# Reordering the weight preparation of a fused cross-attention and FP4 feed-forward kernel on eight cores

### Which function is being tuned?

```python
xn = layernorm(x)                                   # x: (32, 64, 512)
q = xn @ Wq     # 32 heads of 128;  k = ctx @ Wk, v = ctx @ Wv: 8 heads of 128
q, k = rope(q), rope(k)
s = where(mask == 0, -1e9, q @ k.T / sqrt(128))     # each k, v head serves four q heads
x = x + softmax(s) @ v @ Wo                         # Wo: (4096, 512)
packed, scales = quantize_to_mxfp4(kernel, 32)      # blocks of 32 along the rows, 512 x 512
x = x + layernorm(x) @ dequantize(packed, scales) + bias
```

### What does the change do?

The raw output weights get a ring of their own (four tiles) that a transfer may refill as soon as the low part is made, where before it waited for the output product; the ring of their high and low parts shrinks from six tiles to four, so that the cast now waits for the product two groups back. The ring of split query tiles grows from two to three. The number of split query tiles stays ten. Value weights use two buffers instead of four. On ScalarE the casts of a step (two output tiles, two query tiles) stand ahead of the exponentials. On VectorE the quantisation's two passes over the whole FFN kernel become passes over each quarter, each quarter is done in two portions at different places of a step, the scale reduction moves behind the scores of group 1, the low part of the normalised input goes to the front, and no output tile's low part is left to VectorE. On GpSimd the low parts stand ahead of the rotations' additions. The load of the FFN kernel is issued somewhat later.

```diff
 Q_SPLIT = 6
-O_RING = 6
+SPLIT_RING = 3
+O_RAW = 4
+O_RING = 4
 K_RING = 4
...
 SCALES = 6
-WHOLE = 2
-ROUND = 4
+ROUND = 6
 PREDECESSOR = 1.0 - 2.0 ** -24
 SMALL = 2.0 ** -22
-OUT_LOW_BY_VECTOR = (0, 1)
+OUT_LOW_BY_VECTOR = ()
...
             def load_v(p):
-                sp.dma_start(VW[:, p], wv[p]).then_inc(d_v[p], 16)
+                if p >= 2:
+                    sp.wait_ge(e_v, p - 1)
+                sp.dma_start(VW[:, p % 2], wv[p]).then_inc(d_v[p], 16)
             def load_o(j):
-                if j >= O_RING:
-                    sp.wait_ge(e_o, 2 * ((j - O_RING) // 2) + 2)
-                sp.dma_start(OR[:, j % O_RING], wo[j]).then_inc(d_o[j % O_RING], 16)
+                if j >= O_RAW:
+                    by_vector = j - O_RAW in OUT_LOW_BY_VECTOR
+                    sp.wait_ge(v_ol if by_vector else g_ol, j - O_RAW + 1 - (0 if by_vector else len(OUT_LOW_BY_VECTOR)))
+                sp.dma_start(OR[:, j % O_RAW], wo[j]).then_inc(d_o[j % O_RAW], 16)
...
             load_k(3)
-            sp.dma_start(fk[:, :, :], fkT).then_inc(d_fk, 16)
             load_q(6)
             load_o(2)
             load_o(3)
             load_q(7)
+            sp.dma_start(fk[:, :, :], fkT).then_inc(d_fk, 16)
             load_v(2)
             load_k(4)
             load_q(8)
+            load_k(5)
+            load_q(9)
             load_o(4)
             sp.dma_start(bias[:, :], fbias).then_inc(d_bias, 16)
-            load_k(5)
-            load_q(9)
             load_q(10)
...
                 r = j % O_RING
-                act.wait_ge(d_o[r], 16 * (j // O_RING) + 16)
-                act.copy(OH[:, r], OR[:, r]).then_inc(a_oh, 1)
+                act.wait_ge(d_o[j % O_RAW], 16 * (j // O_RAW) + 16)
+                if j >= O_RING:
+                    act.wait_ge(e_o, 2 * ((j - O_RING) // 2) + 2)
+                act.copy(OH[:, r], OR[:, j % O_RAW]).then_inc(a_oh, 1)
...
                 act.wait_ge(d_q[i % Q_RING], 16 * (i // Q_RING) + 16)
-                if i >= Q_SPLIT + 2:
-                    act.wait_ge(e_q, i - 1)
-                act.copy(QH[:, i % 2], QW[:, i % Q_RING]).then_inc(a_qh, 1)
+                if i >= Q_SPLIT + SPLIT_RING:
+                    act.wait_ge(e_q, i - SPLIT_RING + 1)
+                act.copy(QH[:, i % SPLIT_RING], QW[:, i % Q_RING]).then_inc(a_qh, 1)
...
             x_copy(1)
+            x_high()
             values_high(0)
             rope(0)
             rope(1)
-            x_high()
-
+            o_high(0)
+            o_high(1)
             exponentials(0)
-            o_high(0)
+            q_high(6)
             probs_high(0)
-            o_high(1)
+            o_high(2)
+            o_high(3)
             values_high(1)
             out_high(0)
-            q_high(6)
+            q_high(7)
             exponentials(1)
-            o_high(2)
-            q_high(7)
             probs_high(1)
-            o_high(3)
             out_high(1)
             for g in range(3, GROUPS - 1):
                 m = g - 1
-                exponentials(m)
-                q_high(2 * g + 2)
                 o_high(2 * m)
                 o_high(2 * m + 1)
+                q_high(2 * g + 2)
+                q_high(2 * g + 3)
+                exponentials(m)
                 probs_high(m)
-                q_high(2 * g + 3)
                 if v_pair(g):
...
                 dve.wait_ge(a_oh, j + 1)
-                dve.tensor_tensor(OL[:, r], OR[:, r], OH[:, r].bitcast(F32), ALU.subtract).then_inc(v_ol, 1)
+                dve.tensor_tensor(OL[:, r], OR[:, j % O_RAW], OH[:, r].bitcast(F32), ALU.subtract).then_inc(v_ol, 1)
             def round_tile(i, step):
-                raw, c = fk[:, i], grid[:, i % 2]
+                raw, c = fk[:, i], pV[:, 0, :]
                 blocks = lambda v: v.rearrange("p (b k) -> p b k", k=32)
                 if step == 0:
-                    return dve.tensor_scalar(c.bitcast(U32), raw.bitcast(U32), 0x7F800000, 0x00400000,
+                    return dve.tensor_scalar(raw, raw, PREDECESSOR, None, ALU.mult)
+                if step == 1:
+                    return dve.tensor_scalar(raw.bitcast(U32), raw.bitcast(U32), 1, None, ALU.bitwise_or)
+                if step == 2:
+                    return dve.tensor_scalar(grid[:, :].bitcast(U32), raw.bitcast(U32), 0x7F800000, 0x00400000,
                                              ALU.bitwise_and, ALU.bitwise_or)
-                if step == 1:
+                if step == 3:
                     each = least[:, 16 * i:16 * i + 16].unsqueeze(2).broadcast_to([128, 16, 32])
-                    return dve.tensor_tensor(blocks(c), blocks(c), each, ALU.max)
-                if step == 2:
+                    return dve.tensor_tensor(blocks(c), blocks(grid[:, :]), each, ALU.max)
+                if step == 4:
                     return dve.scalar_tensor_tensor(raw, raw, SMALL, c, ALU.mult, ALU.add)
...
                     op = dve.tensor_tensor(least[:, :], power[:, :], amax[:, :], ALU.mult)
-                elif n == 6:
-                    op = dve.tensor_scalar(fk[:, :, :], fk[:, :, :], PREDECESSOR, None, ALU.mult)
-                elif n == 7:
-                    op = dve.tensor_scalar(fk[:, :, :].bitcast(U32), fk[:, :, :].bitcast(U32), 1, None,
-                                           ALU.bitwise_or)
                 else:
-                    op = round_tile(*divmod(n - SCALES - WHOLE, ROUND))
+                    op = round_tile(*divmod(n - SCALES, ROUND))
                 op.then_inc(v_qz, 1)
...
             normalise(1)
+            x_low()
             values_low(0)
...
             key_cos(1)
             dve.wait_ge(d_mask, 16)
             dve.tensor_scalar(mk[:, :], raw_mask[:, :], 0.0, None, ALU.is_equal).then_inc(v_mk, 1)
-            x_low()
             query_cos(2)
             query_cos(3)
             mask_and_maximum(0)
-            quantise_some(0, 6)
             query_cos(4)
+            probabilities(0)
             key_cos(2)
-            probabilities(0)
             query_cos(5)
             probs_low(0)
-            o_low(0)
-            o_low(1)
             values_low(1)
             mask_and_maximum(1)
             out_low(0)
-            quantise_some(6, 8)
+            quantise(0)
+            probabilities(1)
             key_cos(3)
-            probabilities(1)
+            quantise_some(1, SCALES + 3)
             probs_low(1)
             out_low(1)
             for g in range(3, GROUPS + 1):
                 m = g - 1
+                tile = SCALES + ROUND * (m - 2)
                 if g < GROUPS:
                     query_cos(2 * g)
                 mask_and_maximum(m)
                 if g == GROUPS:
                     out_low(m - 1)
                 if m - 2 < FFN_TILES:
-                    quantise_some(SCALES + WHOLE + ROUND * (m - 2), SCALES + WHOLE + ROUND * (m - 1))
+                    dve.wait_ge(v_al, m)
+                    quantise_some(tile + 3, tile + ROUND)
                 if g == GROUPS - 1:
                     query_cos(2 * g + 1)
                 probabilities(m)
...
                     key_cos(g + 1)
+                if m - 1 < FFN_TILES:
+                    quantise_some(tile + ROUND, tile + ROUND + 3)
                 if g == GROUPS:
...
             turn_q(2)
+            turn_k(1)
             turn_q(3)
-            turn_k(1)
+            o_low(0)
+            o_low(1)
             turn_q(4)
             turn_k(2)
+            q_low(6)
             turn_q(5)
-            q_low(6)
             o_low(2)
             o_low(3)
             turn_k(3)
             q_low(7)
             for g in range(3, GROUPS):
+                o_low(2 * g - 2)
+                if g + 1 < GROUPS:
+                    q_low(2 * g + 2)
                 turn_q(2 * g)
-                o_low(2 * g - 2)
-                turn_q(2 * g + 1)
-                if g + 1 < GROUPS:
-                    turn_k(g + 1)
-                    q_low(2 * g + 2)
+                if g == GROUPS - 1:
+                    turn_q(2 * g + 1)
                 o_low(2 * g - 1)
                 if g + 1 < GROUPS:
                     q_low(2 * g + 3)
+                    turn_q(2 * g + 1)
+                if g + 1 < GROUPS:
+                    turn_k(g + 1)
             o_low(14)
```

More of the change, by code:

```diff
@@ L97, in sem @@
             return ctx.enter_context(nc.semaphore(name))
-        with ExitStack() as loads:
-            OR = loads.enter_context(nc.sbuf_tensor("OR", [128, O_RING, 2, EMB], F32))
+        OR = sb("OR", [128, O_RAW, 2, EMB], F32)
         OL = sb("OL", [128, O_RING, 2, EMB], F32R)
@@ L107, in build @@
         QW, KW = sb("QW", [128, Q_RING, KC, 256], F32), sb("KW", [128, K_RING, KC, 128], F32)
-        QH, QL = sb("QH", [128, 2, KC, 256], F32R), sb("QL", [128, 2, KC, 256], F32R)
-        VW = sb("VW", [128, VPAIRS, KC, 256], F32)
+        QH, QL = sb("QH", [128, SPLIT_RING, KC, 256], F32R), sb("QL", [128, SPLIT_RING, KC, 256], F32R)
+        VW = sb("VW", [128, 2, KC, 256], F32)
```

(14 more changed lines are left out.)

### What does the profiler show before the change?

How to read it: one execution, slowest core, us unless ns; L and a number is a source line. 1 busy time by engine, 2 the same in 40 slices (tenths; PEclk the granted TensorE clock), 3 DMA queues, 4 the chain that set the end, 5 groups by cost and what they waited for, 6 DMA issues and landing times.

```text
span 176.5 us, 2837 instructions; the slowest of 8 cores (174.3 to 176.5 us)
## 1 busy us (share of the span) xinstructions
PE 165.7 (94%) x1086; PEld 146.2 (83%) x1086; DVE 110.4 (63%) x187; ACT 66.3 (38%) x189; POOL 90.2 (51%) x60
## 2 busy tenths in 40 slices
PE   7789999999999699999999799999998999999983
PEld 7768888987797598988997699889896996888963
DVE  0700199899989459824887278806983466366763
ACT  2110220061359325903094309512492233774020
POOL 0610034243324593599309980996249984744160
PEclk9969999999999999999999999999999999999999
DMA  4889999999970079039600450060002500000003
GB/s 116 240 295 316 342 322 343 322 327 329 300 235 16 0 172 337 29 98 238 202 0 4 142 214 0 2 205 36 0 0 22 219 2 2 0 4 0 0 0 119
DMA packets 8029, 24.49 MB, mean 139 GB/s; under 512 B 1040, under 2 KB 1552, under 8 KB 7888
## 3 DMA queue, kind: packets, MB, share of 16 engines
q1 hardware_dynamic: 7632, 23.99, 42.6%
q0 software_dynamic: 96, 0.26, 0.5%
q10 hardware_dynamic: 288, 0.07, 0.2%
HBM read 23.79 MB, written 0.52 MB: 138 GB/s over the span
## 4 chain that ended last, share of the span: by engine, by line
PE 56%; DVE 22%; POOL 8%; ACT 6%; issue 4%; DMA 2%; DVEq 0%; POOLq 0%
PE pO L410 12%; PE pKV L288 9%; DVE qx L698 6%; PE pS L366 5%; PE pQ L330 5%; PE pQ L332 4%; PE pQ L331 4%; PE pQ L288 3%; PE pV L400 3%; POOL QL L938 3%; ACT pS L583 3%; DVE qT L692 2%; POOL qT L946 2%; PE pO L288 2%; DMA acc<-x 2%
## 5 line engine op out<-in xcount | busy, mean ns | idle before, releaser
L934 POOL TENSOR_TENSOR OL<-OR,OH 128x1024 fp32r<-128x1024 f32 x14 | 33.4, 2387 | 26.8 <-ACT OH L557 26.8
L583 ACT ACTIVATE pS<-pS,nmx 128x64 f32<-128x64 f32 x64 | 18.6, 297 | 45.5 <-DVE nmx L724 45.5
L946 POOL TENSOR_TENSOR qT<-qT,qx 128x512 f32<-128x512 f32 x16 | 20.5, 1283 | 23.5 <-DVE qx L698 23.5
L938 POOL TENSOR_TENSOR QL<-QW,QH 128x1024 fp32r<-128x1024 f32 x10 | 23.8, 2376 | 3.7 <-ACT QH L572 3.7
L330 PE MATMUL pQ<-XH,QH 128*128 128x256 f32 x80 | 23.2, 289 | 2.1 <-POOL QL L938 2.1
L288 PE MATMUL pQ<-XT,QW 128*128 128x256 f32 x96 | 23.4, 402 | 0.7 <-ACT XT L561 0.7
L410 PE MATMUL pO<-OH,AH 128*128 128x512 f32 x56 | 23.6, 421 | 0.0
L332 PE MATMUL pQ<-XH,QL 128*128 128x256 f32 x80 | 22.6, 283 | 0.0
L331 PE MATMUL pQ<-XL,QH 128*128 128x256 f32 x80 | 22.6, 283 | 0.0
L698 DVE TENSOR_TENSOR qx<-pQ,SIN 64x512 f32<-64x512 f32 x32 | 22.0, 688 | 0.7
L288 PEld LDWEIGHTS pQ<-XT,QW 128*128 128x128 f32 x96 | 19.2, 202 | 3.7 <-ACT XT L561 0.9
(11 more groups left out here) (130 smaller groups left out, 280.4 us busy)
## 6 DMA issues: line engine op xcount, KB each, us to landing
QW<-wq SPq DMA_DIRECT2D x16, 512.0 KB, 9.6
OR<-wo SPq DMA_DIRECT2D x16, 512.0 KB, 7.2
KW<-wk SPq DMA_DIRECT2D x8, 256.0 KB, 9.6
VW<-wv SPq DMA_DIRECT2D x4, 512.0 KB, 13.2
fk<-fkT SPq DMA_DIRECT2D x1, 1024.0 KB, 17.6
acc<-x SPq DMA_DIRECT2D x2, 256.0 KB, 4.1
CT<-ctxT SPq DMA_DIRECT2D x1, 512.0 KB, 7.9
bias<-fbias SPq DMA_DIRECT2D x1, 256.0 KB, 16.4
```

The costliest lines, as they stand in the source:

```text
L583: made = act.activation(s8[:, a], s8[:, a], ACT.Exp, bias=nmx[:, a:a + 1], accum_out=rsum[:, a:a + 1])
L934: pool.tensor_tensor(OL[:, r], OR[:, r], OH[:, r].bitcast(F32), ALU.subtract).then_inc(g_ol, 1)
L938: pool.tensor_tensor(QL[:, i % 2], QW[:, i % Q_RING], QH[:, i % 2].bitcast(F32), ALU.subtract).then_inc(g_ql, 1)
L946: pool.tensor_tensor(dst, dst, qx[:, i % 2].rearrange("p (h b q) -> p b h q", h=2, q=SEQ), ALU.add).then_inc(g_qr, 1)
```

### How long did it take before?

| | us |
|---|---|
| median of 3 runs | 177.11 (177.06 to 177.68) |
| the profiled execution's own time | 178.32 |
| its span on the slowest core | 176.5 (cores 174.3 to 176.5) |
| TensorE busy | 165.7 (94%) |
| VectorE busy | 110.4 (63%) |
| GpSimd busy | 90.2 (51%) |
| ScalarE busy | 66.3 (38%) |

### What did the forecast say?

The prediction took TensorE to set the time, with 4.7 us of waits to win back. 177.1 us less 4.3 won plus 0.6 lost at the end gave 173.4; it predicted 173.5 us, between 172.2 and 176.3.

### Faster or slower?

The kernel now needs 1.6% more time.

The changed kernel takes 180.23 us (median of five executions) against 177.11 us before: a ratio of 1.0155, with a 95% interval of 1.0124 to 1.0186. It is 3.1 us slower by the medians, which is beyond the noise though under 2%, where 3.6 us faster was forecast.

What follows compares the result with a forecast made beforehand.

Steps and rivals of the forecast that it cites:

- TensorE sets the time, and its waits for probabilities and query tiles, 4.7 us, can be won, 4.3 of them here.: TensorE stands still five times: three for normalised probabilities (2.6 us), two for a query tile's low part (2.1 us).
- The scale operations leave their place ahead of the first probabilities; the passes over the FFN kernel become pieces elsewhere.: VectorE: reduction (2.21 us) and scale operations leave, two 1.14 us whole-kernel passes are split; early probability waits should go.
- The smaller ring of high and low parts of the output weights costs 0.6 us at the end.: At the end, the last but one cast waits for group 5's output product, ahead of the last exponentials; perhaps 0.6 us.
- It would be slower if the casts ahead of the exponentials delayed the probabilities in steps 3 to 6.: Two more casts, 1.05 us each, delay each step fully: 8.4 us lost against 4.7 won, 180.8 us; slower 0.08.

### Why was the prediction wrong?

The prediction was 173.5 us, from 172.2 to 176.3, with 0.84 for faster; the kernel took 180.23 us, 3.1 us more than before.

The main cause: the change puts eight VectorE operations (five small ones that make the scales, and the first three on quarter 0 of the FFN kernel) between group 1's probabilities and their low part, which TensorE wanted 1.3 us after the first of the eight began (56.97 against 55.69 us). These eight took 5.1 us, as two of them stood still beside GpSimd instructions (0.67 and 2.30 us, where they took 0.20 and 0.23 us before). TensorE waited 4.5 us, and then ran at half clock for some 6 us, which cost 2.9 us more on core 0. With the low part moved ahead of the eight operations, and GpSimd's low part of query tile 7 moved into an idle stretch, the same kernel took 172.51 us against 177.18 (ratio 0.972, interval 0.968 to 0.976). That is 7.7 us under the changed kernel. 7.5 of them stand at the scores of group 2 on core 0, which begin at 60.27 and not at 67.79 us. With TensorE's wait filled by 72 products of zeros, which held the clock up and left the low part late, they begin at 64.93, so 4.66 us are the late low part and 2.86 us the clock.

Point by point:

- *TensorE sets the time, and its waits for probabilities and query tiles, 4.7 us, can be won, 4.3 of them here.* Right in kind, with the term under-sized. In the changed kernel the waits for query tiles are gone and 0.9 us of the 2.6 us for probabilities stay. With the low part and GpSimd's instruction moved, the kernel is 4.7 us faster than before, where the sum of the forecast gave 3.7: on core 0 four waits of 4.3 us in all went, and the scores of group 7 came 5.3 us earlier. That this net gain equals the 4.7 us of waits is chance.
- *The scale operations leave their place ahead of the first probabilities; the passes over the FFN kernel become pieces elsewhere.* This is the step that failed. It priced what left a place and did not follow it to the place where it went. "Elsewhere" was in front of the low part of group 1's probabilities, which TensorE wants almost at once; the eight operations there are 0.2 to 0.4 us each, 2.5 us in all even without a neighbour. The forecast looked only at what stands ahead of the transposes, as the waits of before were there; the new wait stands at the values, where the kernel before has none.
- *An operation takes what its row shows.* The forecast did not say so, but it took the durations so. The comparison of 64 elements, 0.23 us before, took 2.30 us, as GpSimd was making a low part of 2.34 us at that moment. With the low part of the probabilities first and nothing else changed, three other operations were hit, the eight took 8.8 us, and the wait only moved to the low part of the outputs (2.3 us) and the probabilities (2.1 us): the four cores with a mean clock of 0.97 or more spanned 175.4 to 177.6 us. With GpSimd's low part alone moved, the comparison took 0.23 us. The Trainium skill, "SBUF — State Buffer", section "Who interferes with whom", states that a VectorE instruction with two SBUF inputs contends with a GpSimd instruction that reads SBUF, that one in a mode that uses both ports and a GpSimd instruction shut each other out for a whole instruction, and that on trn2 `tensor_reduce` never contends. The trace agrees: the comparison has two SBUF inputs and ended within 0.1 us of GpSimd's low part, and the reduction over the FFN kernel took 2.27 us with a GpSimd low part beside its first 1.3 us and 2.28 us with GpSimd idle. In which mode the operations with one input ran, the trace does not show.
- *A wait costs its own length.* This too was taken for granted and not said. The wait cost 4.5 us and 2.9 us more. Before the stretch TensorE ran without a pause at 2.4 GHz; with 4.5 us of no product the granted clock fell to 0.50, that is 1.2 GHz, until about 67.6 us, and products started 0.21 us apart instead of 0.12. With 72 products of zeros in the wait the clock stayed at 1.00 and the time was 177.27 us (ratio to the kernel before 0.9996), though the low part came as late as ever. In the kernel before, waits of up to 1.3 us from 40 us on left the clock at 1.00. With the low part of the probabilities alone moved, a wait of 2.3 us was followed by some 3 us of half clock on three of four cores. The Trainium skill, "TensorE: Matmul & The Clock Gate", section "What's actually happening", says that the throttled state is the default and activity releases it; the trace agrees, with the half clock behind the one long pause and none where the products of zeros filled it.
- *The smaller ring of high and low parts of the output weights costs 0.6 us at the end.* Right in kind and nearly in size: the cast of the last but one output tile waited 2.4 us for the output product, the last exponentials began behind it, and from the scores of group 7 to the end the kernel lost 0.8 us (0.6 us with the low part and GpSimd's instruction moved).
- *It would be slower if the casts ahead of the exponentials delayed the probabilities in steps 3 to 6.* Right not to be counted on: between the scores of groups 2 and 6 the changed kernel gains 2.6 us on the one before, so these steps lose nothing. The kernel was slower for a reason that the prediction had not named; that the 180.8 us it gave for this case lie near the 180.23 measured is chance.

What stays open: the two moves were not timed one by one with all cores at full clock. On cores with a mean clock of 0.97 or more the median span was 176.2 us with the low part of the probabilities alone moved, 174.4 us with GpSimd's low part alone moved and 170.3 us with both, where the changed kernel spans 176.4 to 178.3 us. So both moves are needed for the whole gain, and what each brings alone does not simply add up to it. Also 0.2 us of the 7.7 are not assigned, and what length of pause brings the half clock was not tried out.

### What carries over to other kernels?

When a change moves work along an in-order engine, find what stands behind its new place and when the consumer wants it; a sum over what leaves the old place is half of the account. The time of a small VectorE operation on SBUF alone can hang on what GpSimd does beside it: here one comparison took 0.23 us or 2.30 us, while the reduction over the FFN kernel, also on SBUF alone, took 2.3 us either way. Such operations fit best into a stretch in which GpSimd is idle. A pause of TensorE has to be priced with the clock behind it: here 4.5 us of pause cost up to 7.5 us, and pauses of 2.3 us were followed by half clock on three of four cores, while pauses of up to 1.3 us, from 40 us on in the kernel before, left the clock in full.

### What did the runs show of the hardware?

The exclusion goes by instruction and by the operands' place: in the changed kernel L794 and L797, all in SBUF, ended within 0.1 us of GpSimd's instruction, whereas VectorE's rotations, which read a bank of PSUM and one SBUF operand, took 0.69 us beside a low part on GpSimd (68.71 on VectorE, 67.09 to 69.46 on GpSimd) as they do with GpSimd idle. And products of zeros, 72 of them in 4.19 us, kept the clock at 2.4 GHz through a pause: worth 2.9 us on core 0 here, though the wait itself stayed. The half clock can begin within the pause or behind it: in the changed kernel at about 60.8 us on core 0, in a pause from 56.97 to 61.45; with the low part of the probabilities alone moved, on core 4, at about 67.9 us, 1.4 us after a pause of 2.3 us had ended.
